# A transformer stack on one core: the cached keys turned by VectorE from a gathered copy instead of by TensorE

## What was changed

All pages of the cache that a batch row needs are copied once, early, by 128 copies that GpSimd issues from HBM to a DRAM scratch in the order of the keys, for all heads (32 keys x 8 heads x 256 floats each). For each step the keys are then loaded by four DMAs as 32x32 blocks, each block on the partitions of its quarter of the head dimension, and the values by one DMA. VectorE's 32x32 transpose turns the 16 columns of blocks in one instruction into an SBUF tile, placed between `masked(0)` and `masked(1)`. ScalarE makes the high part of it as before, from SBUF; the low part moves from VectorE to GpSimd, ahead of `rotate`. TensorE's four transposes per step are gone, with their wait for bank 7. The four semaphores of the exponentials become one that counts.

```diff
         wq_in = at("wq_in", 180224, [P, C, QKV], F32)
         wo_in = at("wo_in", 192512, [P, QH, H], F32)
-        kv_in = [at("kv_in0", 200704, [P, KC - 1, 2 * D], F32), at("kv_in1", 204800, [P, KC - 1, 2 * D], F32)]
+        v_in = [at("v_in0", 200704, [P, KC - 1, D], F32), at("v_in1", 202752, [P, KC - 1, D], F32)]
+        k_in = [at("k_in0", 204800, [P, L], F32), at("k_in1", 206848, [P, L], F32)]
+        kT_raw = at("kT_raw", 64000, [P, L], F32)
         junk = at("junk", 208896, [P, QH + 1, D], F32)
...
 
         ps = ctx.enter_context(nc.psum_tensor("ps", [P, 8, 512], F32))
+        kv_rows = nc.dram_tensor("kv_rows", (B, L, G, 2 * D), F32, kind="Internal").ap()
 
...
                 sp.dma_start(wo_in[:], ap["wo"][one(g)].rearrange("o p h n -> (o p) h n")).then_inc(s_wod, 16)
 
-            page_regs = [sp.alloc_register(f"page{j}") for j in range(NPP)]
-
             def load_kv(g, b, u, n=None):
 
-                sp.load(page_regs, pages[0:1, bass.ds(b * NPP, NPP)])
+                rows = kv_rows[one(b), :, one(g), :].rearrange("o k g n -> (o k) (g n)")
                 if n is not None:
                     sp.wait_ge(s_kt, n - 1)
+                for j in range(D // PAGE):
+                    sp.dma_start(k_in[u][cut(j, PAGE)].rearrange("a (i n) -> a i n", n=PAGE),
+                                 rows[:, cut(j, PAGE)].rearrange("(i a) n -> a i n", a=PAGE)).then_inc(s_kd[u], 16)
+                if n is not None:
                     sp.wait_ge(s_vl, n - 1)
-                for j in range(NPP):
-                    page = sp.snap(page_regs[j], min_val=0, max_val=PAGES - 1)
-                    sp.dma_start(kv_in[u][cut(j % PPC, PAGE), j // PPC, :],
-                                 ap["kv"][one(page), :, one(g), :].rearrange("o k g n -> (o k) (g n)"),
-                                 ).then_inc(s_kvd[u], 16)
+                sp.dma_start(v_in[u][:], rows[:, D:].rearrange("(c p) n -> p c n", p=P)).then_inc(s_vd[u], 16)
 
             load_wq(0)
             load_wo(0)
-            sp.wait_ge(s_small, 16 * SMALL)
+            sp.wait_ge(s_page[0], 2 * NPP * 16)
             load_kv(0, 0, 0)
...
                     wait_wq(sp, g + 1)
                     load_wq(g + 1)
+                sp.wait_ge(s_page[1], (B - 2) * NPP * 16)
                 with sp.Fori(1, B // 2) as p:
...
             gp.memset(neg_half[:], -0.5).then_inc(s_const, 1)
 
+            page_regs = [gp.alloc_register(f"page{j}") for j in range(NPP)]
+            gp.wait_ge(s_small, 16 * SMALL)
+            for b in range(B):
+                gp.load(page_regs, pages[0:1, cut(b, NPP)])
+                for j in range(NPP):
+                    page = gp.snap(page_regs[j], min_val=0, max_val=PAGES - 1)
+                    gp.dma_start(kv_rows[b, cut(j, PAGE)].rearrange("k g n -> k (g n)"),
+                                 ap["kv"][one(page)].rearrange("o k g n -> (o k) (g n)")).then_inc(s_page[b >= 2], 16)
+
             gp.wait_ge(s_res, 2 * C)
...
                 gp.wait_ge(s_qab, n + 1)
                 gp.tensor_tensor(q_rot[:], q_a[:], q_b[:], ALU.add).then_inc(s_qr, 1)
-                gp.tensor_tensor(v[u][1][:, 0:KC - 1, :], kv_in[u][:, :, D:], f32(v[u][0][:, 0:KC - 1, :]),
+                gp.tensor_tensor(v[u][1][:, 0:KC - 1, :], v_in[u][:], f32(v[u][0][:, 0:KC - 1, :]),
                                  ALU.subtract).then_inc(s_vl, 1)
+
+            def keys(n):
+                gp.wait_ge(s_kth, n + 1)
+                gp.tensor_tensor(kTl[:, 0:L], kT_raw[:], f32(kTh[:, 0:L]), ALU.subtract).then_inc(s_ktl, 1)
 
...
                 if is_step(n, G * B):
                     return
+                keys(n)
                 rotate(n, 1 - u)
...
             def keys(n):
                 act.wait_ge(s_kt, n + 1)
-                copy(kTh[:, 0:L], ps[:, 7, :]).then_inc(s_kth, 1)
+                copy(kTh[:, 0:L], kT_raw[:]).then_inc(s_kth, 1)
 
             def values(n, u):
 
-                act.wait_ge(s_kvd[u], (n // 2 + 1) * (16 * NPP))
-                copy(v[u][0][:, 0:KC - 1, :], kv_in[u][:, :, D:])
+                act.wait_ge(s_vd[u], (n // 2 + 1) * 16)
+                copy(v[u][0][:, 0:KC - 1, :], v_in[u][:])
 
...
                     lo(wol[:, h, :], wo_in[:, h, :], woh[:, h, :]).then_inc(s_wol, 1)
 
-            def keys(n):
-                dve.wait_ge(s_kth, n + 1)
-                lo(kTl[:, 0:L], ps[:, 7, :], kTh[:, 0:L]).then_inc(s_ktl, 1)
+            def keys(n, u):
+                dve.wait_ge(s_kd[u], (n // 2 + 1) * (16 * (D // PAGE)))
+                if not is_step(n, 0):
+                    dve.wait_ge(s_ktl, n)
+                dve.transpose(kT_raw[:], k_in[u][:]).then_inc(s_kt, 1)
 
...
                 dve.wait_ge(s_rs, n)
                 masked(0)
+                if not last:
+                    keys(n, 1 - u)
                 masked(1)
...
                     dve.wait_ge(s_s[QH - 1], n)
                     mask_of(n, shifted(b, 1), 1 - u)
-                    keys(n)
                     rope_q(n, shifted(b, 1))
...
 
 
-            def turn_keys(n, u):
-                pe.wait_ge(s_kvd[u], (n // 2 + 1) * (16 * NPP))
-                for c in range(KC - 1):
-                    ins = pe.transpose(ps[:, 7, cut(c)], kv_in[u][:, c, 0:D], ident[:])
-                ins.then_inc(s_kt, 1)
-
             def project(n, g, new_weights, xs=xs):
...
                 pe.wait_ge(s_ktl, n)
                 for h in range(QH):
-                    if h == 2 and not last:
-                        pe.wait_ge(s_acc, n)
-                        turn_keys(n, 1 - u)
                     if h >= 2:
...
 
                 pe.wait_ge(s_otl, n)
-                if last:
-                    pe.wait_ge(s_acc, n)
-                else:
-                    pe.wait_ge(s_ktl, n + 1)
+                pe.wait_ge(s_acc, n)
                 wait_wo(pe, g + 1 if is_row(b, 0) else g + 2)
```

More of the change, by code:

```diff
@@ L208, in cond_resid_kernel @@
         s_wol, s_wop = sem("wo_lo"), sem("wo_lo_by_pool")
-        s_kvd = [sem("kv_loaded0"), sem("kv_loaded1")]
+        s_page = [sem("first_pages_gathered"), sem("other_pages_gathered")]
+        s_kd = [sem("k_loaded0"), sem("k_loaded1")]
+        s_vd = [sem("v_loaded0"), sem("v_loaded1")]
         s_xsh, s_xsl = sem("xs_hi"), sem("xs_lo")
@@ L214, in cond_resid_kernel @@
         s_kab, s_ks, s_kr = sem("k_rope_terms"), sem("k_rope_sum"), sem("k_rotated")
-        s_kt, s_kth, s_ktl = sem("kT_cached"), sem("kT_hi_ready"), sem("kT_lo_ready")
+        s_kt, s_kth, s_ktl = sem("k_blocks_turned"), sem("kT_hi_ready"), sem("kT_lo_ready")
         s_knt, s_knh, s_knl = sem("kT_new"), sem("kT_new_hi"), sem("kT_new_lo")
@@ L220, in cond_resid_kernel @@
         s_s = [sem(f"scores_masked{h}") for h in range(QH)]
-        s_e = [sem(f"exp{h}") for h in range(QH)]
+        s_e = sem("exp")
         s_ri = [sem(f"row_inverse{h}") for h in range(QH)]
@@ L534, in _ @@
             rotate(0, 0)
+            keys(0)
             xs_lo(1, 1)
@@ L757, in step @@
                     act.activation(prob[:, h, :], prob[:, h, :], ACT.Exp, bias=neg_max[:, h:h + 1], scale=-1.0,
-                                   accum_out=row_sum[:, h:h + 1]).then_inc(s_e[h], 1)
+                                   accum_out=row_sum[:, h:h + 1]).then_inc(s_e, 1)
                 if last:
@@ L1046, in _ @@
             finish_key(0)
-            keys(0)
+            keys(0, 0)
             queries(0)
@@ L1076, in inverse @@
                 def inverse(h):
-                    dve.wait_ge(s_e[h], n)
+                    dve.wait_ge(s_e, n * QH - (QH - 1 - h))
                     dve.reciprocal(row_inv[:, h:h + 1], row_sum[:, h:h + 1]).then_inc(s_ri[h], 1)
@@ L1338, in _ @@
             project(0, 0, False, xs0)
-            turn_keys(0, 0)
             pe.wait_ge(s_r1, 2 * C)
```

## The computation

```python
q = _rope(_rmsnorm(x @ Wq.T, q_norm_w), pos)             # 8 x 128 x 32 heads x 128
k = _rope(_rmsnorm(x @ Wk.T, k_norm_w), pos)             # 8 x 128 x 8 heads x 128
v = x @ Wv.T
kc = k_cache[block_table].reshape(bsz, 512, 8, 128)      # 16 pages of 32 keys per row
vc = v_cache[block_table].reshape(bsz, 512, 8, 128)
k_all, v_all = concat(kc, k), concat(vc, v)              # 640 keys
scores = where(valid, q . k_all * SCALE, -1e30)
x = x + (softmax(scores) . v_all) @ Wo.T
```

## The kernel as it stood

| what | value |
|---|---|
| median time, three runs | 1437.09 us |
| profiled execution, first to last instruction (span) | 1433.1 us |
| PE busy (TensorE matmul) | 1405.0 us, 98% |
| DVE busy (VectorE) | 1032.5 us, 72% |
| ACT busy (ScalarE) | 834.4 us, 58% |
| POOL busy (GpSimd) | 638.8 us, 45% |
| granted TensorE clock, mean | 0.995 |
| DMA packets, bytes | 65115, 84.15 MB |
| loads of cached keys and values | 1024 of 32.0 KB, 1.7 us each to landing |

### Its profile

How to read it: one execution, slowest core, us unless ns; L and a number is a source line. 1 busy time by engine, 2 the same in 40 slices (tenths; PEclk the granted TensorE clock), 3 DMA queues, 4 the chain that set the end, 5 groups by cost and what they waited for, 6 DMA issues and landing times.

```text
span 1433.1 us, 27799 instructions
## 1 busy us (share of the span) xinstructions
PE 1405.0 (98%) x8080; PEld 1230.8 (86%) x8080; DVE 1032.5 (72%) x2312; ACT 834.4 (58%) x2135; POOL 638.8 (45%) x700
## 2 busy tenths in 40 slices
PE   9799999999999999999999999999999999999999
PEld 8588877888888888888888988888889898889987
DVE  4444331987788777877887788778877877887777
ACT  3433311386566657666766676567656666766664
POOL 0000001465555455544555455555555645555542
PEclk9899999999999999999999999999999999999999
DMA  9411211211121113111211021112111211111124
GB/s 190 100 44 46 101 41 64 84 31 30 30 104 30 31 32 104 30 32 32 104 31 30 29 102 29 29 29 103 31 32 32 104 30 32 32 60 30 48 100 177
DMA packets 65115, 84.15 MB, mean 59 GB/s; under 512 B 18741, under 2 KB 58038, under 8 KB 61878
## 3 DMA queue, kind: packets, MB, share of 16 engines
q1 hardware_dynamic: 65078, 83.69, 19.6%
HBM read 81.52 MB, written 2.10 MB: 58 GB/s over the span
## 4 chain that ended last, share of the span: by engine, by line
PE 89%; DVE 5%; issue 2%; SPq 2%; DMA 1%; ACT 1%; POOL 0%; DVEq 0%; POOLq 0%
PE ps L1145 25%; PE ps L1147 24%; PE ps L1146 24%; PE ps L1388 10%; PE ps L1326 2%; PE ps L1306 1%; SPq L347 1%; DMA b_in<-in_b_up 1%; DVE wq_lo L801 1%; DVE prob L1070 1%; PE ps L1162 1%; PE ps L1330 0%; DVE w_lo L801 0%; ACT wq_hi L572 0%; PE ps L1232 0%
## 5 line engine op out<-in xcount | busy, mean ns | idle before, releaser
L551 POOL TENSOR_SCALAR prob<-prob,row_inv 128x640 f32<-128x640 f32 x256 | 211.9, 840 | 260.5 <-DVE row_inv L1078 255.9
L1070 DVE CUSTOM_DVE_ANT_0 prob<-ps,row_mask,neg_scale 128x640 f32<-128x640 f32 x256 | 222.9, 881 | 142.5 <-PE ps L1147 142.5
L757 ACT ACTIVATE prob<-prob,neg_max 128x640 f32<-128x640 f32 x256 | 212.7, 831 | 114.0 <-DVE neg_max L1070 114.0
L801 DVE TENSOR_TENSOR pT_lo<-ps,pT_hi 128x512 fp32r<-128x512 f32 x320 | 206.8, 678 | 2.5 <-ACT pT_hi L572 2.5
L572 ACT ACTIVATE pT_hi<-ps 128x512 fp32r<-128x512 f32 x320 | 170.6, 603 | 32.5 <-PE ps L1388 32.5
L1145 PE MATMUL ps<-wq_hi,xs_hi 128*128 128x512 f32 (+1 forms) x512 | 173.1, 338 | 0.1
L1145 PE MATMUL ps<-kT_hi,qT_hi 128*128 128x320 f32 x512 | 164.8, 322 | 8.3 <-DVE neg_max L1070 6.3
L1146 PE MATMUL ps<-wq_lo,xs_hi 128*128 128x512 f32 (+1 forms) x512 | 172.8, 338 | 0.0
L1147 PE MATMUL ps<-wq_hi,xs_lo 128*128 128x512 f32 (+1 forms) x512 | 172.1, 336 | 0.0
L1388 PE MATMUL ps<-ident,prob 128*128 128x128 f32 x1280 | 161.2, 273 | 1.8 <-POOL prob L551 1.8
L1147 PE MATMUL ps<-kT_hi,qT_lo 128*128 128x320 f32 x512 | 158.6, 310 | 0.0
(11 more groups left out here) (221 smaller groups left out, 3469.8 us busy)
## 6 DMA issues: line engine op xcount, KB each, us to landing
kv_in<-in_kv SPq DMA_DIRECT2D x1024, 32.0 KB, 1.7
wq_in<-in_wq SPq DMA_DIRECT2D x8, 1536.0 KB, 7.4
w_in<-in_w SPq DMA_DIRECT2D x9, 1024.0 KB, 5.2
wo_in<-in_wo SPq DMA_DIRECT2D x8, 1024.0 KB, 4.8
w_up_in<-in_w_up SPq DMA_DIRECT2D x11, 512.0 KB, 3.3
b_in<-in_b_up SPq DMA_DIRECT2D x24, 176.0 KB, 12.7
w_dn_in<-in_w_dn SPq DMA_DIRECT2D x4, 704.0 KB, 4.1
xT<-in_xT SPq DMA_DIRECT2D x4, 512.0 KB, 5.6
```

The costliest lines, as they stand in the source:

```text
L551: gp.tensor_scalar(prob[:, h, :], prob[:, h, :], row_inv[:, h:h + 1], 1.0, ALU.mult, ALU.mult).then_inc(s_pn[h], 1)
L757: act.activation(prob[:, h, :], prob[:, h, :], ACT.Exp, bias=neg_max[:, h:h + 1], scale=-1.0, accum_out=row_sum[:, h:h + 1]).then_inc(s_e[ ...
L801: return dve.tensor_tensor(out, in_, f32(hi), ALU.subtract)
L1070: dve.tensor_tensor_reduce(out=prob[:, h, :].rearrange("p (k n) -> p k n", k=2), in0=ps[:, bank:bank + 2, 0:KHALF], in1=row_mask[u][:].rea ...
```

## Timing with the edit

Slower: a run takes 3.8% more time than it did.

The changed kernel takes 1493.76 us (median of four runs, 1492.61 to 1494.59) against 1438.05 us before: a ratio of 1.0384, 95% interval [1.036, 1.0407], so 55.7 us slower, and beyond the forecast range.

The account below looks back on a forecast made before the run. TensorE was taken to bound the attention part. VectorE's turn adds 25 to 32 us by delaying head 3, the removed transposes save 4, the rest stays off the path: 1463 us expected, 8 in 10 between 1448 and 1485.

Parts of the forecast that it names:

- TensorE's transposes of the keys were free where they stood: Between the scores of heads 1 and 2: the four turns cost almost nothing, since head 2's scores wait for masked(0) anyway.
- saving of 0.06 us a step: Before head 2's scores: without the turns TensorE still waits for VectorE, so 63 x 0.06 = 4 us are saved.
- the way to the other side: If head 2's scores need not wait for masked(0): 0.41 us off each step, about 1411 us; chance of faster 0.12.
- the turn on VectorE delays head 3 by 0.4 to 0.5 us a step: Between masked(0) and masked(1): a turn of 0.6 to 0.7 us against 0.2 slack, 63 times, adds 25 to 32 us.
- the rest stays off the path: Outside VectorE's turn: page copies run under the feed-forward part; a late last page or small key packets could add some us.
- the subtraction moved to GpSimd costs nothing: On GpSimd before the mean square: the subtraction takes 1.29 us, starting in a 1.12 us hole that grows with TensorE's delay.

## Looking back

### Why the forecast had the right sign and the wrong size

The main cause: VectorE's new turn of the keys stood between its two passes over the scores of heads 0 and 1, and TensorE's scores of head 3 wait for the second pass. A step went from 17.13 to 17.67 us, 34.8 us over 62 steps. With the turn moved behind that second pass, and nothing else touched, a step took 17.14 us and the kernel 1455.5 instead of 1493.8 us. The profiled executions lie 58.8 us apart: besides the steps, 8.5 us are the first turn of keys, 7.4 the copies of the pages (the gather), 2.7 the end of the program, and 5.4 lie in the first load of adapters, which scatters by as much between executions.

- That TensorE's transposes of the keys were free where they stood, because TensorE had to wait there for VectorE's pass over head 0 anyway: right. With three of the four transposes left out of each step, the old kernel took 1438.3 us against 1437.3, and TensorE sat idle in their place. The forecast's saving of 0.06 us a step was not there: head 2's scores begin 0.95 us behind the start of that pass, with the turns or without. What the forecast read as a saving is the time between the end of the pass and the start of the matmul that waited for it, 0.06 us before and 0.07 after.
- That the way to the other side, the 0.41 us of transposes coming off each step, would need head 2's scores not to wait: right, and it didn't come about.
- That the turn on VectorE delays head 3 by 0.4 to 0.5 us a step: right in mechanism, and mis-sized in its sum. The turn took 0.71 us, 0.63 from its start to the next pass; it made VectorE's second pass end 0.55 us later, and head 3 began 0.42 us later. The 0.42 fits partly by luck: the forecast set 0.6 to 0.7 us against a slack of 0.2, and the slack was 0.13, as the released matmul starts 0.07 us behind the pass. What the sum lacked is that the first matmul behind the wait took another 0.11 us: TensorE lost 0.53 us in an ordinary step and 34.8 us in 62, where the forecast had 25 to 32 less 4.
- That the rest stays off the path, with the page copies running under the feed-forward part, where a late page or small key packets "could add some us": wrong, and the step that put the time outside the range. Two things that the forecast passed over or left at those "some us" cost another 15.9 us, and both lie ahead of the second step. No page came late (the last copy was issued at 138.9 us, the first keys were loaded at 257.7). But the gather's copies kept the DMA engines busy (share 0.89 from 60 to 200 us, 0.18 before), the first block's weights landed in 10.6 instead of 3.3 us, and the stretch up to the first rotated queries took 7.4 us longer; without the gather it was back at 243.5 us, from 250.9. And the first turn of keys, which had no place in the sum at all, moved behind VectorE's finished key while ScalarE still asked for it ahead of the accumulator's seeds: TensorE sat idle 5.1 us, its clock fell to 1.2 GHz, and from the first to the second step 25.7 us passed instead of 17.2. With that one turn made early the kernel took 1484.5 us, and 18.9 us passed there. The copies cost something at the end too: GpSimd, which issued them, took 11.88 us for its closing DRAIN instead of 1.41, and the program ended 5.38 instead of 2.44 us behind VectorE's last result; without the copies it was 2.43 again.
- That the subtraction moved to GpSimd costs nothing: right as far as the runs reach. It takes 1.28 us there, and in the kernel with the turn moved, the gather left out and the first turn early it was still in place, at 17.14 us a step (median).

With those three edits together (without the gather it does not follow the block table) the kernel took 1442.5 us, 0.43% above the old one. What stays is not explained. In its profiled execution, one of the faster ones, the 62 steps took 2.3 us more than before, mostly in one step of eight (18.1 instead of 17.7 us), and the way from the first to the second step 1.7 us more; the old kernel with three of four transposes left out took as long there, so that part need not belong to the change. Why GpSimd's DRAIN is longer behind the copies is not shown either, only that it comes and goes with them.

### What to carry to other kernels

Work taken from the busiest engine is worth what that engine does not then spend waiting: look at what the instruction behind it waits for before counting its duration as a gain. When work is added to an engine with idle time, place it in that idle time and not ahead of a result that the bounding engine needs; here one place further on was worth 38 us in the medians, 32 of them seen in the steps. A pass through the loop is not the whole sum: look also at where the first instance of the moved work stands in every engine's order, at what the new transfers share the DMA engines with, and at what the end of the program waits for.

### What the runs showed of the hardware

VectorE's 32x32 transpose of a 128x512 fp32 tile took 0.706 us on the mean, hardly more than its subtraction over a tile of that size (0.69 us). The Trainium skill, "Vector Engine (DVE) Microarchitecture Reference", section "The reshape front-end and per-opcode configuration", says that the transpose is pipelined to one element per cycle and lane; the trace agrees in that 512 elements cost hardly more than in an elementwise pass.

The Trainium skill, "VectorE: DVE Perf Modes", section "Rules for kernel authors", calls VectorE's transpose the fastest for 32x32 blocks, and names TensorE for 128x128 where the result may go to PSUM. The trace agrees with the second: four 128x128 fp32 transposes held TensorE for 0.41 us (and sixteen others in the same step for 1.67, 0.42 for four), against VectorE's 0.71 us for the same keys.

A matmul with 320 columns that had waited a quarter of a microsecond took 0.25 us to the next start instead of 0.15, at a granted clock of 1.00. In the trace its weight load starts together with it (both at 784.65), where in the unbroken stream of the kernel before the load starts 0.14 us ahead (713.75 for the matmul at 713.89); that this load is the whole 0.11 us is not shown. Behind 5.1 us without work the granted clock was 0.50, and sixteen transposes took 3.67 instead of 1.97 us.

The key loads in pieces of 128 bytes (2.3 us to landing, 64 KB each) were never what an engine waited for in the loop. GpSimd's closing DRAIN took 11.88 us in each of the three kernels in which it had issued the 128 copies, some 1300 us before, and 1.4 us in the four in which it had issued none. The load of the adapters in the first 50 us scatters by 9 us between the seven executions that were profiled, so that two single profiles do not tell differences there.
